# Rows of constant products between the score tiles at the head of two attentions

## The diff under test

Behind every score tile with `s < 0` the program now issues constant 512-column matmuls into bank 7, whose output nobody reads: one behind each tile of unit 0, two behind each tile of a later unit. By the program's order that is 8 + 10 = 18 in the first attention and 4 + 18 = 22 in the second. The loop of `between` moves into a function of its own, and is otherwise as before.

```diff
+    def constants_row(pe, count, bank):
+
+        for _ in range(count):
+            pe.matmul(PS[:, bank, :], sel[:, 0, :], sel[:, 0:4, :].rearrange("p e t -> p (e t)"), start=True, stop=True)
+
     def between(count, bank, free):
 
         class Between(Stage):
             @staticmethod
             def tensor(pe):
                 free(pe)
-                for _ in range(count):
-                    pe.matmul(PS[:, bank, :], sel[:, 0, :], sel[:, 0:4, :].rearrange("p e t -> p (e t)"),
-                              start=True, stop=True)
+                constants_row(pe, count, bank)
         return Between
...
                         _, _, kind, i = ring[n]
                         if kind == "scores":
                             scores(n, i)
+                            if s < 0:
+                                constants_row(pe, 2 if tiles[i][0] else 1, 7)
                         elif kind == "rows":
                             max_rows(n, i)
                         else:
```

## The computation

```python
# layer 0: no mask, one sequence of 1024
scores = jnp.einsum('bhqd,bhkd->bhqk', q, k) * SCALE
attn = jax.nn.softmax(scores, axis=-1)
out = jnp.einsum('bhqk,bhkd->bhqd', attn, v)
# layer 1: rotary Q and K, 4 groups of K and V, causal
scores = jnp.einsum('bhqk,bhsk->bhqs', Q, K) / jnp.sqrt(jnp.float32(k))
scores = jnp.where(causal[None, None], scores, -jnp.inf)
A = jax.nn.softmax(scores, axis=-1)
Y = jnp.einsum('bhqs,bhsk->bhqk', A, V)
```

## Baseline

| what | value |
|---|---|
| time, median of 3 runs | 919.8 us (919.61 to 925.29) |
| the profiled execution: its own time, its span | 920.87 us, 918.7 us |
| mean granted TensorE clock | 0.959 of full speed |
| busy share of the span | PE 93%, PEld 61%, DVE 64%, ACT 51%, POOL 39% |
| chain that ended last | PE 67%, DVE 15%, ACT 6%, issue 5%, DMA 4% |
| first attention: first score tile, first transposed score, first exponential | 40.00, 56.81, 57.65 us |
| its granted clock | 0.73 in 40 to 42 us, 0.50 in each 2 us from 42 to 64, 0.80 in 64 to 66, then 1.00 |
| second attention: first score tile, first transposed score | 449.12, 463.55 us |
| its granted clock | 1.00 in 450 to 452, 0.98 in 452 to 454, 0.50 in each 2 us from 454 to 474, 0.90 in 474 to 476, then 1.00 |

### One profiled run, no edit

How to read it: one execution, slowest core, us unless ns; L and a number is a source line. 1 busy time by engine, 2 the same in 40 slices (tenths; PEclk the granted TensorE clock), 3 DMA queues, 4 the chain that set the end, 5 groups by cost and what they waited for, 6 DMA issues and landing times.

```text
span 918.7 us, 14116 instructions
## 1 busy us (share of the span) xinstructions
PE 853.9 (93%) x5196; PEld 558.0 (61%) x5196; DVE 585.5 (64%) x892; ACT 466.2 (51%) x905; POOL 358.4 (39%) x448
## 2 busy tenths in 40 slices
PE   7879999999879999998899999898999999999994
PEld 5623333333668677776644443377788888888883
DVE  5689999994376777765567777355644544544444
ACT  4137888888465646632046676744433333333423
POOL 3221114420115445334245455330336555655632
PEclk9859999999999999998869999997999999999998
DMA  8877720100002000000983000000111011010001
GB/s 242 173 195 141 124 62 9 63 1 3 1 1 95 1 1 0 1 1 21 266 138 96 25 1 3 1 2 0 70 70 37 33 69 69 1 69 1 0 1 46
DMA packets 22184, 49.02 MB, mean 53 GB/s; under 512 B 5252, under 2 KB 9540, under 8 KB 20836
## 3 DMA queue, kind: packets, MB, share of 16 engines
q0 software_dynamic: 11040, 31.27, 13.7%
q1 hardware_dynamic: 10932, 16.79, 6.9%
q10 hardware_dynamic: 144, 0.07, 0.0%
HBM read 36.58 MB, written 13.63 MB: 55 GB/s over the span
## 4 chain that ended last, share of the span: by engine, by line
PE 67%; DVE 15%; ACT 6%; issue 5%; DMA 4%; POOL 2%; SPq 1%; ACTq 0%; DVEq 0%; POOLq 0%
PE PS L555 37%; PE PS L849 10%; PE PS L831 9%; DVE mx L924 6%; PE PS L800 5%; ACT pt L890 3%; DVE stats L333 2%; DMA q_t<-scr_q 1%; DVE f_g L1341 1%; PE PS L805 1%; PE PS L819 1%; ACT g_hi L1249 1%; DMA wraw<-in_w_attn 1%; PE PS L812 1%; DVE x_res L389 1%
## 5 line engine op out<-in xcount | busy, mean ns | idle before, releaser
L924 DVE TENSOR_REDUCE mx<-PS 128x2 f32<-128x1024 f32 (+1 forms) x224 | 246.6, 1109 | 38.1 <-PE PS L800 17.3
L890 ACT ACTIVATE pt<-PS 128x512 f32<-128x512 f32 x448 | 222.9, 550 | 88.5 <-PE PS L831 88.5
L1836 DVE TENSOR_TENSOR m_glo<-m_g,m_ghi 128x512 fp32r<-128x512 f32 x64 | 82.6, 1290 | 127.6 <-ACT m_ghi L1816 127.6
L849 PE MATMUL PS<-pt,vaug 128*32 128x256 f32 (+1 forms) x1664 | 140.2, 387 | 1.9 <-ACT o_t L899 0.9
L1852 POOL TENSOR_TENSOR m_sw<-m_s,wb 128x512 f32<-128x512 f32 x64 | 82.7, 1292 | 138.2 <-ACT m_s L1682 112.3
L1682 ACT ACTIVATE m_s<-PS 128x512 f32<-128x512 f32 x64 | 38.3, 598 | 166.4 <-PE PS L555 166.4
L831 PE MATMUL PS<-q_t,k_t 64*128 64x512 f32 x448 | 108.8, 481 | 7.7 <-ACT pt L890 6.2
L800 PE MATMUL PS<-k_t,q_t 64*128 64x512 f32 (+1 forms) x448 | 97.5, 432 | 9.1 <-DVE mx L924 7.1
L831 PEld LDWEIGHTS PS<-q_t,k_t 64*128 64x128 f32 x448 | 43.1, 187 | 102.0 <-ACT pt L890 83.9
L555 PE MATMUL PS<-xhi,w_hi 128*128 128x512 f32 x256 | 100.9, 394 | 0.0
L555 PE MATMUL PS<-xhi,w_lo 128*128 128x512 f32 x256 | 100.6, 393 | 0.0
(11 more groups left out here) (241 smaller groups left out, 1476.1 us busy)
## 6 DMA issues: line engine op xcount, KB each, us to landing
stage<-in_w_f POOLq DMA_DIRECT2D x7, 1536.0 KB, 7.1
k_t<-scr_k POOLq DMA_DIRECT2D x6, 512.0 KB, 6.8
stage<-in_w_f POOLq DMA_DIRECT2D x6, 512.0 KB, 3.8
k_t<-scr_k POOLq DMA_DIRECT2D x8, 256.0 KB, 4.3
scr_k<-parts SPq DMA_DIRECT2D x8, 256.0 KB, 3.8
q_t<-scr_q POOLq DMA_DIRECT2D x8, 256.0 KB, 7.7
q_t<-scr_q POOLq DMA_DIRECT2D x4, 512.0 KB, 6.2
q_t<-scr_q POOLq DMA_DIRECT2D x2, 1024.0 KB, 11.7
```

What stands on the lines that cost most here:

```text
L849: m = pe.matmul(PS[32 * j:32 * j + 32, 7, lo - 256 * half:256], vaug[:, kt, w:w + 32], pt[:, s % 4, par, lo:hi], start=kt == 0, stop=s + 1 ...
L890: act.activation(pt[:, s % 4, par, q0:HALF], PS[:, 4 + (2 * s + par) % 3, q0:HALF], ACT.Exp, scale=0.25).then_inc(s_e, 1)
L924: dve.tensor_reduce(mx[:, u % 4, qt:qt + 5:4, kh], PS[:, 2 * (n % 2):2 * (n % 2) + 2, 0:w], AX.X, ALU.max).then_inc(s_max, 1)
L1836: dve.tensor_tensor(m_glo[:, k % 3, :], m_g[:, k % 2, :], m_ghi[:, k % 3, :].bitcast(F32), ALU.subtract)\
```

## Timing with the edit

Run time went up by 1.5%.

The kernel with the rows takes 934.25 us, median of 4 runs (932.25 to 940.9), against 919.98 us before (919.61 to 925.29): a ratio of 1.0154, 95% interval 1.009 to 1.0219. It is slower by 14.3 us. The profiled execution is the longest of the four, 940.9 us with a span of 939.2; the mean granted clock fell from 0.959 to 0.943 in it, and lay between 0.952 and 0.956 in the other three.

What follows compares the result with a forecast made beforehand. It took VectorE's reductions to bound the first head and half-clock TensorE the second. Terms of +0.8 - 1.8 and +3.5 - 5.5 us gave -3.0, so 917.0 us, with 8 in 10 between 913.5 and 922.0.

Steps and rivals of the forecast that it cites:

- 4.3 us against it: Both heads: forecast cost of the added matmuls, 0.8 us in the first attention and 3.5 in the second.
- 7.3 of savings from a full clock: Savings from an earlier full clock: 1.8 us in the first attention, 5.5 in the second.
- a loss of over 1%: Whole kernel: outcome slower by over 1%, given chance 0.03.
- VectorE sets the pace of unit 0, and a row fits its waits: First attention's head: eight VectorE reductions, 1.14 us each, set the pace; TensorE waits 0.34 us per pair, so rows fit.
- The forecast's own figure for a row at half clock: One constant matmul: 0.24 us at full clock, about twice that at half, an estimate.
- Ten rows behind unit 1 of the first attention cost about 0.8 us: First head: at half clock 5 tiles of some 1.45 us exceed VectorE's 1.14; less 0.77 slack, about 0.8 us.
- The clock comes back in units 1, before the first exponentials: Both heads: dense rows restore full clock some microseconds into units 1; a pair then takes 0.50 us instead of 0.79.
- the savings of 1.8, 3.5 and 2 us: Full-clock gains: first attention's 7 us at half clock 1.8, second's 11 us about 3.5, its nine tiles about 2.
- Eighteen rows in the second head cost 3.5 us, or 5.5 at half clock: Second head: 18 rows cost 4.3 us at full clock, 8 at half, less some 2 of waits; entered as 3.5 or 5.5.
- unit 0's four, put at nothing: Second head: rows behind unit 0 were taken to fit the waits, at no cost.
- The way to the other side: Both heads: waits between rows keep the clock at half; rows cost 0.8 + 5.5 us, about 925 us; no separate chance given.

## Review

### Why the prediction was wrong

I forecast 917.0 us (913.5 to 922.0), and 934.25 was measured. The main cause is time on TensorE ahead of the first exponentials, nearly all of it at half clock: 5.4 us in the first attention and 0.7 + 7.3 = 8.0 us in the second, 13.4 in all, where the median grew by 14.3. The forecast had set 4.3 us against it and counted on 7.3 of savings from a full clock, which never came. I had given a loss of over 1% a chance of 0.03. With the rows in the second attention alone, that attention's head was as long as with all of them and the first was as before, at 929.21 us against 922.49; with one row fewer behind each tile of the later units the time was 927.07.

- **VectorE sets the pace of unit 0, and a row fits its waits: wrong, by a term left out.** The forecast's own figure for a row at half clock, about 0.48 us, was more than the wait of 0.34 us that it was to fit; it could fit only because a pair's 0.80 us of busy time holds pipeline length, its columns taking 0.43. But the row takes 96 partitions, the score pair 64 rows of the array each. A pair starts 0.72 us after the row ahead of it, of which 0.43 is columns; the other 0.29 is as long as the weight load, which the trace now shows outside of running columns; the row starts 0.72 us behind the pair in the same way. Tiles came every 1.44 us, not every 1.13, and the eight reductions ended about 2 us later. With rows of 64 partitions in the same places they came every 1.13 us, and so did those with rows of 96 in the run with one row behind each tile, where the clock was still full (1.13 us). The Trainium skill, "TensorEngine Tiling (Array Packing)", section Key Properties, says that changing the tiling mode, not just the tile, drains the engine; this trace agrees that a change costs, 0.29 us each at half clock, but does not part the drain from the bare weight load.
- **Ten rows behind unit 1 of the first attention cost about 0.8 us: mis-sized.** The tile was 1.88 us, not 1.45. Its columns take 3 x 0.43 = 1.28, less than forecast, as the tiles with rows of 64 partitions show; two changes of shape add 0.6. From the first tile of unit 1 to the first transposed score it took 61.94 - 52.58 = 9.36 us instead of 56.81 - 50.87 = 5.94: 3.4 us more. Of the first head's 5.4 us, 4.1 were gone with rows of 64 partitions.
- **The clock comes back in units 1, before the first exponentials: this step turned the sign.** It did not come back in any of the variants with rows between the tiles. I had it from 15 such rows back to back, and took a nearly full TensorE for the same thing. In the second head TensorE was busy 16.00 of 16.00 us at a granted clock of 0.50. All rows in one piece ahead of the first transposed scores did raise it, after some 6 us, so the premise held for back-to-back rows of full height, and failed for rows between 64-row pairs. Why is not shown. So the savings of 1.8, 3.5 and 2 us were all absent.
- **Eighteen rows in the second head cost 3.5 us, or 5.5 at half clock: mis-sized.** At half clock the forecast's figures, 8 us less 2 of waits, give 6 and not 5.5. They cost 7.3 us, and unit 0's four, put at nothing, another 0.7. A tile with two rows was 0.95 us longer, of which 0.86 is their columns: changes of shape cost hardly anything here, as the mask brings two of them to each tile with and without rows. Nine times 0.95 is 8.6 us, so the waits filled were some 1.3 us, an estimate by difference, and not 2; two waits of TensorE, 0.43 and 0.50 us, stand in the trace of before. With one row behind each tile instead of two this stretch was 3.7 us shorter, 0.41 us a row.
- **Even a clock brought back is worth little here.** With all rows of each head in one piece it was full at both first exponentials, the pieces took 7.1 and 8.0 us, and the exponentials of the first attention ran 1.2 us shorter, not 1.8; those of the second not at all, as the clock fell again some 4 us after the first of them. The time was 931.58 us.
- **The way to the other side was named rightly in kind** (the clock stays at half through both heads), but not in its reason, waits between the rows: TensorE had none for 16 us of the second head. It put the rows at 0.8 + 5.5 = 6.3 us, where 13.4 were measured: 4.6 more in the first attention, by the changes of shape and by the rows of unit 0 that were to be free, and 2.5 more in the second, where it had too much for waits and nothing for unit 0.

Left open is the late return of the clock, 33 us past the second attention's first exponential instead of 10. It cost 8.3 us in the profiled execution of the change and as much in that of the 64-partition rows. Long runs came once in 4 of the change and once in 6 with rows in the second attention alone (940 us), and once in 6 with the 64-partition rows (935.34). No run with one row or with the rows in one piece had such a length, 12 in all, nor any of before. It is a tail and not the main cause of the median: the shortest run of the change is still 12.3 us over 919.98, and the profiled execution with the rows in the second attention alone had none of it and was 7.6 us over the median of before. Whether two interleaved rows make it likelier is not shown by so few runs.

### What to carry to other kernels

In these runs filler for TensorE's clock was free only where TensorE waited long enough at the clock it really had, with its weight load counted: give it the array shape of its neighbours, or price each change of shape. Before adding it, ask what a full clock would save behind it (here 1.2 us in one attention and nothing in the other) and measure whether the filler raises the clock in its place; that a profile shows TensorE busy all the time does not say so.

### What the runs showed of the hardware

Busy time did not bring the clock up, even where the columns had no gaps: with 64-partition rows in unit 1, tiles of three 0.43 us column streams followed each other every 1.28 us, TensorE was busy 6.96 of 7.00 us from 51 to 58, and the clock stayed at 1.2 GHz until about 66. Eighteen 96-partition rows back to back, begun at half clock at 55.53 in the kernel with the rows in one piece, had it at 2.4 GHz by 62. The fifteen rows that both kernels have ahead of the second attention took 5.28 us after the change as against 5.29 before; in the kernel before they began at 443.52, and the granted clock was 0.70 in 443.5 to 444, 0.50 from there to 447 and 0.89 in 447 to 447.5, so it fell just behind their start. The row after the change:

```profile
449.97 5.28 PE L290 MATMUL PS<-sel 96*128 96x512 f32 x15
```

A row on 64 partitions started 0.59 us behind the start of the pair ahead of it instead of 0.72. In unit 1 the first matmul of the next pair even started at 54.74, ahead of the second row at 54.92, which the program issues before it; 96-partition rows and pairs show no such overlap, and start in the program's order.
